# Cross-attention of a decoder layer: rotary queries of two heads in one product, with an exchange product and a new order of work

## What was changed

Per pair of heads, one product now gives 128 plain rotary rows (64 of each head). ScalarE copies them twice (rounded, and plain); GpSimd makes the low part and the product with cosine. TensorE multiplies both parts by an exchange matrix, VectorE takes the sine product from PSUM, GpSimd adds. ScalarE and VectorE then place high and low parts of a head together in one 128-row operand, and the key's halves are both the same 64 rows, so the rotary scores take two products where they took three. Queries, mixed latents and their evictions are made for two heads at once. Scores of the next head stand ahead of what follows, and the border is interleaved with the first heads of the next batch.

```diff
-            for c, (rows, hi, hi_lo, lo) in enumerate(chunks(wr, slice(0, H * L))):
-                for copy in range(2):
-                    plain.append((r_qr[:, c, :].rearrange("p (h r) -> p h r", r=R), rows,
-                                  *[doubled(a, copy) for a in (hi, hi_lo, lo)]))
+            for c, part in enumerate(chunks(wr, slice(0, H * R))):
+                plain.append((r_qr[:, c, :], *part))
...
# ScalarE
+                def plain_rope(pair, j):
+                    act.wait_ge(qr_mm, pair.done(j))
+                    act.activation(qp[0][:], qr_ps[:, 0:S], ACT.Copy)
+                    act.activation(qplain[:], qr_ps[:, 0:S], ACT.Copy).then_inc(qr_out, 1)
+
+                def rope(unit, pair, j):
+                    if j:
+                        act.wait_ge(s_mm, unit.done(2 * j - 1))
+                    act.wait_ge(qr_rot, pair.done(j))
+                    for n in range(2):
+                        rows = slice(n * R, (n + 1) * R)
+                        act.activation(qr[n][rows, :], qrot[rows, :], ACT.Copy).then_inc(qr_hi, 1)
+
+                def query(pair, j):
+                    act.wait_ge(qa_mm, pair.done(j))
+                    act.activation(flat(q[0]), qa_ps[:], ACT.Copy).then_inc(qa_hi, 1)
...
+                    for j in range(1, HP - 1):
+                        a, b = 2 * j, 2 * j + 1
+                        mixed(pair, j - 1)
+                        plain_rope(pair, j + 1)
+                        probs_t(unit, a)
+                        exps(unit, b)
+                        query(pair, j + 1)
+                        rope(unit, pair, j + 1)
+                        if a == CONTEXT_AT:
                             context(nxt)
+                        probs_t(unit, b)
+                        exps(unit, a + 2)
...
# VectorE
+                def rotated(pair, j):
+                    v.wait_ge(swap_mm, pair.done(j))
+                    v.tensor_tensor(qsin[:], qr_ps[:, S:2 * S], ksin[:], ALU.mult).then_inc(sin_done, 1)
+
+                def rope(unit, a):
+                    for n in range(2):
+                        rows, other = slice(n * R, (n + 1) * R), slice((1 - n) * R, (2 - n) * R)
+                        v.wait_ge(qr_hi, unit.done(a + n))
+                        v.tensor_tensor(qr[n][other, :], qrot[rows, :], qr[n][rows, :].bitcast(F32),
+                                        ALU.subtract).then_inc(qr_lo, 1)
...
+                    for j in range(1, HP - 1):
+                        a, b = 2 * j, 2 * j + 1
+                        mixed(pair, j - 1)
+                        masked(unit, b)
+                        probs_t(unit, a)
+                        rotated(pair, j + 1)
+                        normalize(unit, b)
+                        query(pair, j + 1)
+                        rope(unit, a + 2)
+                        if b == CROSS_NORM_AT:
                             next_norm = norm(nxt)
+                        probs_t(unit, b)
+                        masked(unit, a + 2)
+                        last = norm_piece(b) or last
+                        last = norm_piece(b + 1) or last
+                        normalize(unit, a + 2)
...
# GpSimd
+                def rotated(pair, j):
+                    g.wait_ge(qr_out, pair.done(j))
+                    g.tensor_tensor(qp[1][:], qplain[:], qp[0][:].bitcast(F32), ALU.subtract).then_inc(qp_lo, 1)
+                    g.tensor_tensor(qcos[:], qplain[:], kcos[:], ALU.mult).then_inc(cos_done, 1)
+                    g.wait_ge(cos_done, pair.done(j))
+                    g.wait_ge(sin_done, pair.done(j))
+                    g.tensor_tensor(qrot[:], qcos[:], qsin[:], ALU.add).then_inc(qr_rot, 1)
...
# TensorE
+                def rope(pair, j):
+                    pe.wait_ge(sin_done, pair.done(j - 1))
+                    from_latent(qr_ps[:, 0:S], wr, j % HP, qr_mm)
+
+                def swapped(pair, j):
+                    pe.wait_ge(qp_lo, pair.done(j))
+                    pe.matmul(qr_ps[:, S:2 * S], swap[:], qp[0][:], start=True, stop=False)
+                    pe.matmul(qr_ps[:, S:2 * S], swap[:], qp[1][:], start=False, stop=True).then_inc(swap_mm, 1)
...
-                        last = product(pe, s_ps[:, t * S:(t + 1) * S], [w[:, rows] for w in qr[n]], [w[:] for w in kr],
-                                       False, True)
+                        bank = s_ps[:, t * S:(t + 1) * S]
+                        product(pe, bank, [w[:, n, rows] for w in q], [w[:] for w in kt], True, False)
+                        pe.matmul(bank, qr[n][:, rows], kr[0][:], start=False, stop=False)
+                        last = pe.matmul(bank, qr[n][:, rows], kr[1][:], start=False, stop=True)
...
-                        last = product(pe, z_ps[:, 0:S], [w[:, k, :] for w in kn], [w[:, k, :] for w in pt], k == 0,
-                                       k == ST - 1)
+                        last = product(pe, z_ps[:], [w[:, k, :] for w in kn],
+                                       [w[:, k, :, :].rearrange("p h t -> p (h t)") for w in pt], k == 0, k == ST - 1)
...
-                    for h in range(H - 2):
-                        scores(unit, h + 1)
-                        probs_t(unit, h)
-                        query(unit, h + 2, h + 2)
-                        if h == 0:
-                            pe.wait_ge(kn_ready, now.done(1, 1))
-                        if h == 1:
-                            pe.wait_ge(out_ready, now.done(1, SEED))
-                        if h >= 1:
-                            projected(unit, h - 1)
-                        mixed(unit, h)
+                    for j in range(1, HP - 1):
+                        a, b = 2 * j, 2 * j + 1
+                        rope(pair, j + 1)
+                        scores(unit, pair, b)
+                        probs_t(unit, a)
+                        query(pair, j + 1, 0)
+                        query(pair, j + 1, 1)
+                        swapped(pair, j + 1)
+                        if j == 1:
                             pe.wait_ge(out_ready, now.done(1, SEED))
+                        projected(pair, a - 2, both)
+                        projected(pair, b - 2, both[:1])
+                        probs_t(unit, b)
+                        projected(pair, b - 2, both[1:])
+                        scores(unit, pair, a + 2)
+                        mixed(pair, unit, j)
```

More of the change, by code:

```diff
@@ L64, in done, with __init__ @@
         return self.values(H, h + 1 + SEED)
+class Pair:
+    def __init__(self, values):
+        self.values = values
+    def done(self, j):
+        return self.values(H // 2, j + 1 + SEED)
 class Batch:
@@ L152, in piece @@
             return self.variance()
-        return self.newton(n - 1) if n < 4 else self.apply(n - 4)
+        if n == 1:
+            return self.estimate()
+        return self.newton(n - 2) if n < 5 else self.apply(n - 5)
     def whole(self):
-        for n in range(2 * self.tiles + 4):
+        for n in range(2 * self.tiles + 5):
             last = self.piece(n)
@@ L786, in cross_attention @@
             kt, kr, kn = parts("kt", [P, S]), parts("kr", [P, S]), parts("kn", [P, ST, L])
-            q = [parts(f"q{n}", [P, S]) for n in range(2)]
-            qr = [parts(f"qr{n}", [P, S]) for n in range(2)]
-            tq = [sb(f"tq{n}", [P, S]) for n in range(2)]
+            q = parts("q", [P, 2, S])
+            qr = [sb(f"qr{n}", [P, S], F32R) for n in range(2)]
+            qp = parts("qp", [P, S])
+            qplain, qcos, qsin, qrot = (sb(n, [P, S]) for n in ("qplain", "qcos", "qsin", "qrot"))
             pr = [sb(f"pr{n}", [P, ST, S]) for n in range(2)]
@@ L893, in probs_t, with mixed @@
                     act.wait_ge(t_mm, unit.done(h))
[L894 to L898, removed]
+                    act.activation(pt[0][:, :, h % 2, :], t_ps[:].rearrange("p (k t) -> p k t", k=ST),
+                                   ACT.Copy).then_inc(pt_hi, 1)
+                def mixed(pair, j):
+                    act.wait_ge(z_mm, pair.done(j))
+                    act.activation(flat(z[0]), z_ps[:], ACT.Copy).then_inc(z_hi, 1)
                 first, unit = Batch(Values(act), 0), Unit(Values(act))
@@ L906, in _ @@
                 rotated_keys(first)
-                query(unit, 0)
-                query(unit, 1)
+                pair = Pair(Values(act))
+                plain_rope(pair, 0)
+                query(pair, 0)
+                rope(unit, pair, 0)
+                plain_rope(pair, 1)
                 exps(unit, 0)
                 latent_rows(first)
+                exps(unit, 1)
+                query(pair, 1)
+                probs_t(unit, 0)
+                rope(unit, pair, 1)
+                probs_t(unit, 1)
@@ L929, in _ @@
                     probs_t(unit, H - 1)
-                    query(unit, H)
+                    plain_rope(pair, HP)
                     rotated_keys(nxt)
-                    mixed(unit, H - 1)
-                    query(unit, H + 1)
```

(177 more changed lines are left out.)

149 lines of the change are left out of this document (76 added, 73 removed).

## The program it belongs to

```python
kv_c = kv @ W_kvc                       # 256 x 128
q_c = q @ W_dq                          # 256 x 192
q_nope = q_c @ W_uq                     # 16 heads of 128
q_rope = rope(q_c @ W_qr)               # 16 heads of 64
k_nope, v = kv_c @ W_uk, kv_c @ W_uv
k_rope = rope(kv_c @ W_kr)              # 64, shared by the heads
# rope(x) = [x1*cos - x2*sin, x1*sin + x2*cos] for the two halves x1, x2 of the 64 columns
scores = (q_nope @ k_nope.T + q_rope @ k_rope.T) * scale    # masked by segment
out = softmax(scores) @ v
x = x + out.reshape(b, lq, H * 128) @ W_o
```

## The kernel as it stood

| what | value |
|---|---|
| median of three runs | 3339.75 us |
| the profiled execution: its time, its span | 3328.25 us, 3326.4 us |
| TensorE matmul busy, whole span | 3102.9 us (93%) |
| VectorE, ScalarE, GpSimd busy | 64%, 48%, 17% |
| granted TensorE clock, mean | 0.963 of full speed |
| one batch of the cross-attention, 1500 to 2500 us | 1000 us / 11 batches = 90.9 us |

### One profiled run, no edit

One profiled execution on the slowest core, in us unless ns is written; L12 is line 12 of the kernel. 1 busy time (PEld: TensorE's weight loads), 2 busy tenths in 40 slices (PEclk: granted clock), 3 DMA queues, 4 the chain that ended last, 5 costly groups with the idle time before them and its releaser, 6 DMA issues. The chain is left out here.

```text
span 3326.4 us, 64821 instructions
## 1 busy us (share of the span) xinstructions
PE 3102.9 (93%) x22252; PEld 2908.0 (87%) x22252; DVE 2132.9 (64%) x7109; ACT 1585.6 (48%) x4443; POOL 559.5 (17%) x606
## 2 busy tenths in 40 slices
PE   5999999999999994999999999999999997898498
PEld 5999999999999993999999999999999996786497
DVE  5666666666666664677777777777777775676133
ACT  4544545545454553555454545455555544342254
POOL 1000000000000000222222222222222221003566
PEclk8999999999999997999999999999999998598799
DMA  3000000000000005000000000000000003312466
GB/s 130 20 19 19 19 19 25 32 19 19 19 19 19 19 19 169 1 25 25 25 25 25 25 25 25 7 18 25 25 25 25 25 25 116 125 44 82 149 156 155
DMA packets 86431, 148.77 MB, mean 45 GB/s; under 512 B 9934, under 2 KB 23630, under 8 KB 85888
## 3 DMA queue, kind: packets, MB, share of 16 engines
q1 hardware_dynamic: 76240, 131.46, 11.3%
q0 software_dynamic: 10160, 16.93, 2.4%
HBM read 96.96 MB, written 60.70 MB: 47 GB/s over the span
## 5 line engine op out<-in xcount | busy, mean ns | idle before, releaser
L1112 POOL TENSOR_TENSOR b_qr_lo<-b_tq,b_qr_hi 128x256 fp32r<-128x256 f32 x258 | 190.1, 737 | 1105.7 <-ACT b_qr_hi L880 1105.7
L894 ACT ACTIVATE b_pt_hi<-b_t_ps 128x512 fp32r<-128x512 f32 x256 | 153.3, 599 | 322.0 <-PE b_t_ps L1213 321.1
L996 DVE CUSTOM_DVE_ANT_0 b_pr<-b_s_ps,b_mask 128x256 f32<-128x256 f32 x514 | 197.7, 422 | 157.0 <-PE b_s_ps L95 150.6
L888 ACT ACTIVATE b_pr<-b_pr,b_top 128x256 f32<-128x256 f32 x514 | 257.5, 502 | 7.5 <-DVE b_top L996 6.2
L320 ACT ACTIVATE a_pr<-a_pr,a_top 128x128 f32<-128x128 f32 x257 | 103.4, 402 | 291.2 <-DVE a_top L406 291.2
L486 POOL TENSOR_TENSOR a_res<-a_res,a_bp 128x512 f32<-128x512 f32 x32 | 40.8, 1299 | 1112.2 <-DMA a_res<-in_x 1112.2
L988 DVE TENSOR_TENSOR b_q_lo<-b_qa_ps,b_q_hi 128x256 fp32r<-128x256 f32 x258 | 109.5, 424 | 158.1 <-ACT b_q_hi L882 158.1
L1007 DVE TENSOR_SCALAR b_pr<-b_pr,b_rinv 128x256 f32<-128x256 f32 x514 | 203.7, 438 | 9.1
L898 ACT ACTIVATE b_z_hi<-b_z_ps 128x256 fp32r<-128x256 f32 x256 | 98.6, 385 | 230.3 <-PE b_z_ps L95 228.7
L95 PE MATMUL a_o_ps<-a_wp_hi,a_y_lo 128*128 128x512 f32 x512 | 202.6, 396 | 0.0
L95 PE MATMUL b_o_ps<-b_wvo_hi,b_z_lo 128*128 128x512 f32 x512 | 201.7, 394 | 0.0
(11 more groups left out here) (366 smaller groups left out, 11621.3 us busy)
## 6 DMA issues: line engine op xcount, KB each, us to landing
e_xin<-xg SPq DMA_DIRECT2D x8, 1300.0 KB, 9.9
xg<-s_zeros SPq DMA_DIRECT2D x7, 1300.0 KB, 15.9
a_xin<-in_x SPq DMA_DIRECT2D x17, 512.0 KB, 3.5
b_xin<-x SPq DMA_DIRECT2D x17, 512.0 KB, 3.6
b_ctr<-in_ctx_t SPq DMA_DIRECT2D x17, 512.0 KB, 4.5
a_res<-in_x SPq DMA_DIRECT2D x16, 512.0 KB, 4.3
x<-a_res SPq DMA_DIRECT2D x16, 512.0 KB, 2.7
b_res<-x SPq DMA_DIRECT2D x16, 512.0 KB, 5.5
```

Source lines behind the costliest of these rows:

```text
L888: last = act.activation(pr[n][:, t, :], pr[n][:, t, :], ACT.Exp, bias=top[n][:, t:t + 1], scale=-1.0, accum_out=rsum[n][:, t:t + 1])
L894: act.activation(pt[0][:].rearrange("p k t -> p (k t)"), t_ps[:], ACT.Copy).then_inc(pt_hi, 1)
L996: last = v.tensor_tensor_reduce(out=pr[n][:, t, :], in0=s_ps[:, t * S:(t + 1) * S], in1=mask[:, t, :], scale=-scale, scalar=3e38, op0=ALU.add,
L1112: g.tensor_tensor(qr[h % 2][1][:], tq[h % 2][:], qr[h % 2][0][:].bitcast(F32), ALU.subtract).then_inc(qr_lo, 1)
```

## On the chip

The kernel now needs 1.6% less time.

| | before | after |
|---|---|---|
| median | 3339.92 us (3337.65 to 3340.56, 4 runs) | 3281.93 us (3279.26 to 3283.17, 4 runs) |
| ratio, 95% interval | | 0.9835 (0.9822 to 0.9849) |
| profiled execution: time, span | 3328.25, 3326.4 us | 3283.17, 3281.4 us |
| TensorE matmuls in the span | 22252 | 20634 |
| one batch of the cross-attention, steady | 90.80 us | 86.54 us |

What follows compares the result with a forecast made beforehand. TensorE was taken to bound the cross-attention: 3340 less 115 us for matmuls removed, less 10 for the border's idle time, plus 32 for new stalls, gave about 3247 us, range 3205 to 3300.

Steps and rivals of the forecast that it cites:

- right on the side: Whole kernel: faster by over 0.2% at chance 0.92, within 0.2% at 0.03, slower at 0.05.
- TensorE bounds the stretch, and fewer matmuls come off the end: Cross-attention: TensorE busy 98.42 of 100 us at granted clock 1.00, so matmuls removed are what counts.
- 0.90 us a pair, 115 us in all: TensorE, per pair of heads: 7 fewer matmuls, 0.84 us, and mixed latents from 1.44 to 1.38 us; 128 pairs.
- The border gives back 10 us of TensorE's idle time: Border between batches: interleaving it returns part of TensorE's 23 us idle, say 10 us.
- The 23 us of idle time: TensorE in the cross-attention: idle 1.6% of about 1454 us.
- New stalls of 0.25 us a pair, 32 us: TensorE in each pair: a longer chain to the scores and VectorE's strict order add about 0.25 us, 32 us in all.
- VectorE's share: VectorE in the cross-attention: passes partly merged but two small ones added, so busy share rises from 69.8 to nearly 80%.
- Nothing for the two ends of the loop: The loop's first batch and the stretch behind its last: the prediction has no term for them.
- The side way out: Rival: chain or VectorE's order holds TensorE over 1 us a pair, clock falls; 1.1 us costs 140, 3355 us; slower 0.05.
- The prediction's fear of that chain: Rotary chain to a pair's scores: copies, GpSimd, exchange and sine steps make low parts come about when TensorE needs them.

## Afterwards

### Why the prediction was right on the side and 35 us too low

The kernel became faster because TensorE, which bounds the cross-attention, got less to do: 7.15 us less a batch, 114 us over 16 batches. Half of that was given back. The main reason is that GpSimd's new sum, with the GpSimd work that follows it, runs beside VectorE's normalisation of a pair's odd (second) head, which it stretches from 0.61 to between 1.2 and 1.7 us, and TensorE's transposes wait for it.

- *TensorE bounds the stretch, and fewer matmuls come off the end.* Right for the most part. With two products a head put back into the changed kernel, a batch grew by 2.47 us for 3.82 us of work; the other third fell into gaps that were there already.
- *0.90 us a pair, 115 us in all, by the spacing of starts (0.12 us for 256 columns, 0.23 us for 512).* Right: 7.15 us a batch is 0.89 us a pair, 114 us.
- *The border gives back 10 us of TensorE's idle time.* Half of it at most: the old border's gaps closed (1.99 us a batch), but the new border has 1.7 us of its own, the largest 0.45 us ahead of transposes, by the starts of one batch. That leaves some 0.3 us a batch, 5 us. The 23 us of idle time that this was taken from came from busy shares, which hide gaps; by the starts it was 3.56 us a batch, 57 us.
- *New stalls of 0.25 us a pair, 32 us, because the chain to a pair's scores is long.* This is the step that failed, in size and in place. Together with the 10 us this made 22 us net; the gaps in fact grew by 2.89 us a batch (6.45 against 3.56), 46 us. The scores hardly waited (0.02 us a batch behind a projection, 0.12 in the border). The transposes did, 2.21 us a batch behind a projection, for a normalisation whose time the prediction took as fixed. It priced each pass by its mean of before and asked only whether it came in time, not what ran beside it. VectorE's share it had right (nearly 80%; 80.7 measured), but the share did not set the gaps.
- *What showed it.* With the sum moved to VectorE, and VectorE's loop placed so that no pause came in, the normalisation took 0.62 us in every head, a batch 84.65 us in place of 86.54, and the kernel 3251.48 us (0.9750 of the kernel before, 0.9729 to 0.9772). With one more GpSimd pass that nothing waits for, a batch took 88.90 us and the kernel 3315.25 us. So the sum on GpSimd costs some 30 us, 23 of them in the gaps between projection and transposes (2.21 us a batch against 0.75). The first run also shortens the rotary chain by the quicker sum (478 ns for 741), and how much of its 30 us is due to that is not shown.
- *Nothing for the two ends of the loop.* They cost some 12 us: the first batch took 1.05 us longer where a steady one took 4.26 less (5.3 us), and the stretch behind the last batch's latents grew from 18.5 to 25.5 us (7 us), since the border now holds more of a next batch, which after the sixteenth is work for nothing. In the first batch the granted clock was 0.95 after and 0.99 before; in the rest of the loop it was 1.00 in both.

By these, 3340 - 114 + 46 + 12 is 3284 us, beside 3281.93 measured. The side way out, over 1 us of stalls a pair with a falling clock, did not come: gaps grew by 0.36 us a pair, and behind the first batch the granted clock stayed 1.00 in the loop.

The Trainium skill, "SBUF — State Buffer", section "Who interferes with whom", says that VectorE's two-port modes, which a `tensor_scalar` can take, and GpSimd exclude each other for a whole instruction, whichever starts first. The trace agrees: 0.34 us for an undisturbed instruction of the normalisation, up to 0.94 us beside a GpSimd pass of 0.74, while the passes from PSUM kept their times. The same section says that a VectorE instruction with two inputs in SBUF meets a GpSimd instruction that reads SBUF; here the rotary low parts went from 428 to 514 ns when more GpSimd work ran beside them.

Putting the normalisation ahead of the sine product also undid the collision (369 ns an instruction), but made the kernel 3311.09 us: the rotary chain came later and met GpSimd work in its turn (low parts 509 ns), and scores and mixed latents waited 4.5 us a batch. The prediction's fear of that chain was sound; in the order that was built it just did not come to bear.

The profiled executions differ by 45 us and not 58. The stage behind the cross-attention, with the same 2592 matmuls, took 513.3 us at a granted clock of 0.84 in the profile of before, and 523.2 us at 0.82 in that of after; 8.6 us of the difference lie in its first 389 matmuls, where the granted clock was 0.56 before and 0.50 after. The kernel before shows the like in its repeated executions: at a mean granted clock of 0.962 to 0.964 it took 3327 to 3334 us, at 0.960 to 0.961 3338 to 3342 us, and its profile is one of the first kind. All executions of the changed kernel had 0.959 to 0.961. What decides between the two is not shown.

### What to carry to other kernels

When a change moves work to GpSimd, look for what VectorE does at the moment that releases it: a sum that waits for VectorE's product starts right beside VectorE's next instruction, and if that is a pass from SBUF to SBUF, the two take turns. Look for such a pass in the trace of before by its single durations, since a mean hides it (438 ns there stood for 350 alone and up to 833 beside GpSimd). Price it at its disturbed time (here 1.2 to 1.7 us for two instructions in place of 0.61), or put one from PSUM beside it, if the order has room (such passes kept their time here; that order was not tried). And read what an experiment did in the trace before believing its time: the right remedy first came out at nothing, since a pause elsewhere took back what it gave.

### What the hardware showed beyond that

A loop's body can pay at its top for where it lies. With VectorE's loop at 284 instructions, each batch began with 2.4 us in which VectorE waited for nothing that the trace shows, and TensorE soon with it; with 64 semaphore increments ahead of the same loop the pause was gone and the kernel went from 3285.91 to 3251.48 us. At 268 instructions, as the change has them, it did not occur. The Trainium skill, "Runtime: NRT & Kernel Launch", section "Instruction fetch mechanics", says that instructions come in blocks of 256, two of them held at a time, and that a branch to a block that is not held waits for it to be fetched. By that page a body of 284 instructions that lies across three blocks would pay at each return and one across two would not; the run with the shift agrees with that, but the blocks themselves are seen in no trace.
